# First attention: two pairs of PSUM banks that swap roles each turn, two buffers for the values, and another order in the last two turns

### What does this kernel compute?

```python
q = proj(hidden_states, Wq)
k = proj(hidden_states, Wk)
v = proj(hidden_states, Wv)
q = q * beta
scores = jnp.einsum('bhqd,bhkd->bhqk', q, k) / np.sqrt(HEAD_DIM)
scores = jnp.where(causal, scores, jnp.finfo(scores.dtype).min)
attn = jax.nn.softmax(scores, axis=-1)
out = jnp.einsum('bhqk,bhkd->bhqd', attn, v)
out = out.transpose(0, 2, 1, 3).reshape(b, s, D_MODEL)
return jnp.einsum('bsd,ed->bse', out, Wo)
```

### What was edited?

Banks 4/5 and 6/7 become two pairs that alternate by the parity of the chunk: keys of a chunk go into the pair that the values of the chunk before have left, queries, values and the attended output into the other pair. The values get two buffers in SBUF. Within a turn the queries now stand ahead of the output projection. In the last two turns the values of chunk 7 move from turn 6 into turn 7, and the transposes of turn 6 stand ahead of an output projection. ScalarE copies the values without the wait for the attended output, and copies the queries ahead of the projected output. On VectorE, odd turns from turn 1 on have 8 table units in place of 10 and the even ones 11 in place of 9, and four of them stand ahead of the sums in turns 2, 4 and 6 (before: two, in even turns).

```diff
-        v_sb = at("v_sb", o, [NP_, D], F32); o += 4096
+        v_sb = at("v_sb", o, [2, NP_, D], F32); o += 8192
...
-        UNITS_TURN = [9] + [10, 9] * (IN_TURNS - 1) + [0]
+        UNITS_TURN = [9] + [8, 11] * (IN_TURNS - 1) + [0]
...
+        def even(c):
+            return 4 if c % 2 == 0 else 6
+        def k_bank(c):
+            return even(c - 1)
+        def q_bank(c):
+            return even(c)
+        def v_bank(c):
+            return even(c) if c < NCA - 1 else even(c - 1)
+        def o_bank(c):
+            return even(c + 1) if c >= NCA - 2 else even(c)
+        def y_bank(c):
+            return even(NCA - 1) if c >= NCA - 2 else even(c + 1)
...
             def keys(c):
                 pe.wait_ge(x_hi, c + 1)
                 pe.wait_ge(x_lo, c + 1)
-                project(1, 6, k_done)
+                if c:
+                    pe.wait_ge(v_copied, 2 * c)
+                project(1, k_bank(c), k_done)
             def queries(c):
-                pe.wait_ge(k_copied, 2 * c + 2)
-                project(0, 6, q_done)
+                if c >= 2:
+                    pe.wait_ge(ot_hi, 2 * c - 2)
+                    pe.wait_ge(ot_lo, 2 * c - 2)
+                project(0, q_bank(c), q_done)
             def values(c):
+                if c == NCA - 1:
+                    pe.wait_ge(y_copied, 2 * c - 2)
+                else:
+                    pe.wait_ge(q_copied, 2 * c + 2)
...
-            def turn(i, first=False, last=False):
+            def turn(i):
                 scores(i)
-                if not first:
-                    pe.wait_ge(ot_hi, 2 * i)
-                    pe.wait_ge(ot_lo, 2 * i)
-                if not last:
-                    keys(i + 1)
-                if not first:
+                keys(i + 1)
+                queries(i + 1)
+                if i:
                     out_project(i - 1)
-                if not last:
-                    queries(i + 1)
                 prob_transposes(i)
-                if not last:
-                    if not first:
-                        pe.wait_ge(y_copied, 2 * i)
-                    values(i + 1)
+                values(i + 1)
                 attend(i)
...
-            pe.wait_ge(v_copied, 2)
-            turn(0, first=True)
-            for i in range(1, NCA - 1):
+            for i in range(NCA - 2):
                 turn(i)
-            turn(NCA - 1, last=True)
-            pe.wait_ge(ot_hi, 2 * NCA)
-            pe.wait_ge(ot_lo, 2 * NCA)
+            scores(NCA - 2)
+            keys(NCA - 1)
+            queries(NCA - 1)
+            prob_transposes(NCA - 2)
+            out_project(NCA - 3)
+            attend(NCA - 2)
+            scores(NCA - 1)
+            values(NCA - 1)
+            out_project(NCA - 2)
+            prob_transposes(NCA - 1)
+            attend(NCA - 1)
             out_project(NCA - 1)
...
             def turn(i):
                 act.wait_ge(s_done, i + 1)
-                if not first:
+                if i:
                     split_out(i - 1)
-                if not last:
+                if i < NCA - 1:
                     copy_keys(i + 1, 0)
                     copy_keys(i + 1, 1)
+                else:
+                    copy_values(i)
                 if i in begun_in_turn:
                     convert(2 * begun_in_turn[i] + 1)
                 exps(i)
-                if not first:
-                    copy_y(i - 1, stored=not second)
-                if not last:
+                if i < NCA - 1:
                     copy_queries(i + 1)
+                if i and i != NCA - 2:
+                    copy_y(i - 1, stored=i > 1)
                 copy_prob(i)
-                if not last:
-                    if split:
-                        split_x(i + 2)
+                if i == NCA - 2:
+                    copy_y(i - 1)
                 if i - 1 in made_in_turn:
                     table_high(made_in_turn[i - 1])
-                if not last:
-                    act.wait_ge(pv_done, 2 * i + 2)
+                if i < NCA - 2:
+                    split_x(i + 2)
                     copy_values(i + 1)
...
-                early = 0 if i in begun_in_turn or last else 2
+                early = 4 if i and i in made_in_turn else 0
```

More of the change, by code:

```diff
@@ L584, in values @@
                         for a, b in PASSES:
-                            mm = nc.tensor.matmul(PS[:, 4 + t, :], xs[a][:, k, t * P:(t + 1) * P], w_sb[2][b][:, k, :],
+                            mm = nc.tensor.matmul(PS[:, v_bank(c) + t, :], xs[a][:, k, t * P:(t + 1) * P], w_sb[2][b][:, k, :],
                                                   start=(n == 0), stop=(n == 3 * KD - 1))
@@ L613, in attend @@
             def attend(c):
-                pe.wait_ge(q_copied, 2 * min_next(c) + 2)
+                if c == NCA - 2:
+                    pe.wait_ge(q_copied, 2 * c + 4)
+                elif c == 0:
+                    pe.wait_ge(k_copied, 2 * c + 4)
+                elif c < NCA - 1:
+                    pe.wait_ge(y_copied, 2 * c)
                 pe.wait_ge(v_copied, 2 * c + 2)
@@ L619, in attend @@
                         e, r = h // 4, h // 2 % 2
-                        mm = nc.tensor.matmul(PS[32 * (h % 4):32 * (h % 4) + 32, 6 + t, e * P:(e + 1) * P],
-                                              v_sb[:, t, h * HD0:(h + 1) * HD0], probT[:, t, 8 * r + 2 * e + h % 2, :],
+                        mm = nc.tensor.matmul(PS[32 * (h % 4):32 * (h % 4) + 32, o_bank(c) + t, e * P:(e + 1) * P],
+                                              v_sb[:, c % 2, t, h * HD0:(h + 1) * HD0], probT[:, t, 8 * r + 2 * e + h % 2, :],
                                               start=True, stop=True, skip_group_check=True)
@@ L625, in out_project @@
             def out_project(c):
-                if not (isinstance(c, int) and c == NCA - 1):
-                    pe.wait_ge(v_copied, 2 * c + 4)
+                pe.wait_ge(ot_hi, 2 * c + 2)
+                pe.wait_ge(ot_lo, 2 * c + 2)
+                if c < NCA - 2:
+                    pe.wait_ge(k_copied, 2 * c + 6)
+                elif c == NCA - 1:
+                    pe.wait_ge(y_copied, 2 * c)
                 for e in range(KD):
-                    out = PS[:, 4 + e // 2, (e % 2) * CA:(e % 2 + 1) * CA]
+                    out = PS[:, y_bank(c) + e // 2, (e % 2) * CA:(e % 2 + 1) * CA]
                     n = 0
@@ L637, in out_project @@
                         mm.then_inc(wo_done, 1)
-            def min_next(c):
-                return c + 1 if not isinstance(c, int) else min(c + 1, NCA - 1)
-            def turn(i, first=False, last=False):
+            def turn(i):
                 scores(i)
-                if not first:
-                    pe.wait_ge(ot_hi, 2 * i)
-                    pe.wait_ge(ot_lo, 2 * i)
-                if not last:
-                    keys(i + 1)
-                if not first:
+                keys(i + 1)
+                queries(i + 1)
+                if i:
                     out_project(i - 1)
-                if not last:
-                    queries(i + 1)
                 prob_transposes(i)
-                if not last:
-                    if not first:
-                        pe.wait_ge(y_copied, 2 * i)
-                    values(i + 1)
+                values(i + 1)
                 attend(i)
@@ L974, in copy_keys @@
                     for h in range(4):
-                        src = PS[32 * h:32 * h + 32, 6 + bank, (e % 2) * CA:(e % 2 + 1) * CA].rearrange("p (b t) -> p b t", b=BC)
+                        src = PS[32 * h:32 * h + 32, k_bank(c) + bank, (e % 2) * CA:(e % 2 + 1) * CA].rearrange("p (b t) -> p b t", b=BC)
                         ins = nc.scalar.copy(kbd[32 * h:32 * h + 32, e, :, (h % 2) * S:(h % 2 + 1) * S], src)
@@ L982, in copy_queries @@
                     nc.scalar.copy(qT[:, 2 * bank:2 * bank + 2, :].rearrange("p a b -> p (a b)"),
-                                   PS[:, 6 + bank, :]).then_inc(q_copied, 1)
+                                   PS[:, q_bank(c) + bank, :]).then_inc(q_copied, 1)
             def copy_values(c):
@@ L988, in copy_values @@
                     act.wait_ge(v_done, 2 * c + t + 1)
-                    nc.scalar.copy(v_sb[:, t, :], PS[:, 4 + t, :]).then_inc(v_copied, 1)
+                    nc.scalar.copy(v_sb[:, c % 2, t, :], PS[:, v_bank(c) + t, :]).then_inc(v_copied, 1)
             def split_x(c):
@@ L1017, in split_out @@
                     nc.scalar.copy(oT[0][:, :, t * P:(t + 1) * P],
-                                   PS[:, 6 + t, :].rearrange("p (e q) -> p e q", e=KD)).then_inc(ot_hi, 1)
+                                   PS[:, o_bank(c) + t, :].rearrange("p (e q) -> p e q", e=KD)).then_inc(ot_hi, 1)
             def copy_y(c, stored=True):
@@ L1025, in copy_y, with turn @@
                     nc.scalar.copy(yc[:, 2 * bank:2 * bank + 2, :].rearrange("p a b -> p (a b)"),
-                                   PS[:, 4 + bank, :]).then_inc(y_copied, 1)
```

(30 more changed lines are left out.)

### What did one profiled run look like?

How to read it: one execution, slowest core, us unless ns; L and a number is a source line. 1 busy time by engine, 2 the same in 40 slices (tenths; PEclk the granted TensorE clock), 3 DMA queues, 4 the chain that set the end, 5 groups by cost and what they waited for, 6 DMA issues and landing times.

```text
span 959.4 us, 13459 instructions
## 1 busy us (share of the span) xinstructions
PE 867.2 (90%) x5382; PEld 727.2 (76%) x5382; DVE 678.8 (71%) x814; ACT 357.6 (37%) x673; POOL 12.4 (1%) x15
## 2 busy tenths in 40 slices
PE   2879999999869999999989999999995799896997
PEld 2769888988757888788867888888784344685996
DVE  5698979979847997888876887444443574775764
ACT  5366565666453312121221212222221010674553
POOL 1100000000000000000000000000001000000000
PEclk9999999999969999999998999999997799897999
DMA  7002112020316001010000101005526603521000
GB/s 271 23 6 73 45 40 62 23 78 2 130 63 258 17 16 33 1 33 16 16 17 17 52 0 56 1 0 234 183 109 234 248 1 152 242 89 44 1 0 22
DMA packets 23760, 69.77 MB, mean 73 GB/s; under 512 B 2848, under 2 KB 11424, under 8 KB 21152
## 3 DMA queue, kind: packets, MB, share of 16 engines
q1 hardware_dynamic: 23232, 67.52, 19.2%
q0 software_dynamic: 480, 1.57, 0.4%
HBM read 55.98 MB, written 13.11 MB: 72 GB/s over the span
## 4 chain that ended last, share of the span: by engine, by line
PE 83%; DVE 7%; ACT 5%; DMA 3%; issue 2%; POOL 0%; SPq 0%; DVEq 0%; ACTq 0%
PE PS L701 24%; PE PS L719 11%; PE PS L564 10%; PE PS L829 6%; PE PS L914 5%; PE PS L585 5%; PE PS L633 4%; PE PS L767 4%; PE PS L926 2%; PE PS L877 2%; PE PS L608 1%; PE PS L599 1%; PE PS L620 1%; DMA h_dram<-h_tile 1%; ACT kbd L976 1%
## 5 line engine op out<-in xcount | busy, mean ns | idle before, releaser
L701 PE MATMUL PS<-ys,wtabA 128*128 (+1 forms) x576 | 136.5, 393 | 6.9 <-DVE wtabA L1335 5.1
L701 PEld LDWEIGHTS PS<-ys,wtabA 128*128 128x128 f32 x576 | 109.2, 190 | 30.7 <-issue 7.0
L564 PE MATMUL PS<-xs,w_sb 128*128 128x256 f32 x768 | 99.8, 292 | 36.1 <-DVE xs L1347 17.0
L564 PEld LDWEIGHTS PS<-xs,w_sb 128*128 128x128 f32 x768 | 97.4, 200 | 38.0 <-issue 20.8
L1081 ACT ACTIVATE sg<-PS 128x512 f32<-128x512 f32 x44 | 26.3, 599 | 212.7 <-PE PS L701 212.7
L701 PE MATMUL PS<-ys,wtabB 128*128 (+1 forms) x384 | 89.7, 389 | 0.0
L701 PEld LDWEIGHTS PS<-ys,wtabB 128*128 128x128 f32 x384 | 72.1, 188 | 15.0
L1463 DVE TENSOR_TENSOR hf<-sg,PS 128x512 f32<-128x512 f32 x44 | 30.3, 690 | 62.3 <-ACT sg L1081 34.7
L719 PE MATMUL PS<-hs,wtabA 128*128 128x512 f32 x288 | 69.2, 389 | 0.0
L719 PEld LDWEIGHTS PS<-hs,wtabA 128*128 128x128 f32 x288 | 54.1, 188 | 11.2
L976 ACT COPY kbd<-PS 32x256 f32<-32x256 f32 x128 | 46.5, 363 | 34.2 <-PE PS L564 32.7
(11 more groups left out here) (204 smaller groups left out, 1430.8 us busy)
## 6 DMA issues: line engine op xcount, KB each, us to landing
idx_raw<-in_idx SPq DMA_DIRECT2D x22, 384.0 KB, 3.2
w_raw<-in_w SPq DMA_DIRECT2D x5, 1024.0 KB, 5.9
xr<-in_xT SPq DMA_DIRECT2D x8, 512.0 KB, 4.0
y_dram<-yc SPq DMA_DIRECT2D x8, 512.0 KB, 3.7
y_raw<-y_dram SPq DMA_DIRECT2D x4, 1024.0 KB, 8.3
x<-in_xT SPq DMA_DIRECT2D x1, 4096.0 KB, 16.0
wq_sb<-in_wq SPq DMA_DIRECT2D x2, 2048.0 KB, 7.5
h_dram<-h_tile SPq DMA_DIRECT2D x16, 256.0 KB, 2.0
```

The source lines that it names most:

```text
L564: mm = nc.tensor.matmul(out, w_sb[w][a][:, k, e * P:(e + 1) * P], xs[b][:, k, :], start=(n == 0), stop=(n == 3 * KD - 1))
L701: mm = nc.tensor.matmul(PS[:, 4 + 2 * p + q, :], w[a][:, q * D + k * P:q * D + (k + 1) * P], ys[b][:, k, bass.ds(c * CF, CF)], start=(n == ...
```

### How long did it take before?

| | before |
|---|---|
| median of 3 runs | 963.88 us |
| the profiled execution's own time | 961.26 us |
| its span | 959.4 us |
| PE (TensorE) busy | 867.2 us (90%) |
| DVE (VectorE) busy | 678.8 us (71%) |
| ACT (ScalarE) busy | 357.6 us (37%) |
| DMA | 73 GB/s on average |
| mean granted TensorE clock | 0.964 |

### Did it help?

Run time went down by 1.1%.

The changed kernel takes 953.04 us, the median of four executions (951.66 to 957.43), against 963.85 us for the kernel before (963.56 to 963.98): a ratio of 0.9892, 95% interval 0.9861 to 0.9924. A second comparison gave 953.2 against 962.14 us, 0.9909 (0.9875 to 0.9943). The profiled execution of the changed kernel took 957.43 us, the slowest of its four, while the one of the kernel before took 961.26 us; so the two traces differ by less than the medians, 3.8 us in their spans.

What follows compares the result with a forecast made beforehand. TensorE sets the pace in the first attention, with VectorE limiting once both bank waits go. Gains at the start, in turns 2 to 5 and turn 7, with turn 6 level or losing, sum to 5 to 9 us: 957.0 us, 953.5 to 960.5.

Steps and rivals of the forecast that it cites:

- all four terms: First attention: start 1.0 us; turns 2 to 5 8.3 less 4.2; turn 6 nothing or 0.8 lost; turn 7 1 to 3.
- VectorE gives back about 2.1 us in each even turn, and odd turns fit in 28.5 us: Even turns of the first attention: 0.9 us for the first half's normalising, 1.2 us for next keys; odd turns 28.5 us.
- Turns 2 to 5 lose 8.3 us and give back 4.2: Middle turns: four bank waits of 2.07 us go, 8.3 in all; VectorE costs 2 x 2.1 = 4.2 us.
- The start gains 1.0 us, since VectorE has nine units behind the first softmax: Start of the first attention: 1.0 us gained; most of 6.6 us of key-copy waits turns into waits for VectorE.
- Turn 6 gains nothing or loses 0.8 us, turn 7 gains 1 to 3 us: Turn 6: 6 us gap before transposes; turn 7: half clock expected, work fills 2.07 and 4.6 us gaps, softmax chain remains.
- In all 5 to 9 us, likeliest 7, for 957.0 us with a range of 953.5 to 960.5: Whole kernel: total gain and time; faster by over 0.2% with chance 0.92, within 0.2% with 0.04.
- VectorE, nearly full, might stretch every turn and halve the clock again and again, for 967 us: Strongest way to be slower: VectorE stretches every turn, TensorE's gaps halve the clock, about 967 us; slower had chance 0.04.

Runs made afterwards that it cites:

- trace of 951.88 us: The changed kernel, unaltered, measured a second time: 953.2 us (951.88 to 956.1); its profiled execution is the one of 951.88 us.

### Why the prediction named the right cause and missed the size

**The main cause of the gain is that the keys no longer wait for the attended output's bank.** With that wait alone put back into the changed kernel it took 961.79 us where the kernel before took 962.14 us (ratio 0.9992, interval 0.9971 to 1.0012) and the changed kernel 953.2 us. Before, each turn from 1 to 6 had a gap of 2.07 us ahead of the keys (in turn 7 ahead of the output projection), and turns 4 and 5 together took 61.16 us; after, they take 58.80 us, and with the wait put back 61.25 us. The Trainium skill (Perfetto Trace Analysis, Optimization Strategy) says that a gap which repeats on the engine that should be saturated can mean that there is too little SBUF or PSUM for the next tile, and names the number of buffers. The trace agrees with it: 2.07 us in each of seven turns, and gone with another pair of banks.

The prediction had this cause, and also had VectorE as the next limit. What failed is its sum: all four terms were mis-sized, in part in opposite directions, and the range left out how far executions lie apart. The gain by stretch, in us, against the trace before (bounds are the starts of the scores):

| stretch | forecast | trace of 957.43 us | trace of 951.88 us |
|---|---|---|---|
| to turn 2 | 1.0 | -0.16 | 2.88 |
| turns 2 to 5 | 4.1 | 6.11 | 6.20 |
| turn 6 | -0.8 to 0 | -1.41 | -1.41 |
| turn 7 | 1 to 3 | 0.20 | 0.20 |
| sum, to the feed-forward layer | 5 to 9 | 4.74 | 7.87 |
| later layers | no term | -0.94 | 1.43 |

- *VectorE gives back about 2.1 us in each even turn, and odd turns fit in 28.5 us.* Right. Odd turns took 28.44 us. An even one took 30.37 us, 1.93 us more: a wait of 1.04 us of the next keys for the low half of x that VectorE makes for them, where I had 1.2, and the other 0.9 us around the transposes, which wait for the probabilities. The cause was shown as well: with the table units spread as before, the middle turns took 28.45 us and the kernel 943.04 us. So the change's own re-spread of VectorE's work gives back 10.2 us, more than the 8.9 us that the whole change gained in that comparison. In another comparison, where the kernel before took 964.28 us, it took 948.15 us with the old place of the early units (those ahead of the softmax sums) but the new number of units per turn, and 951.19 us with the old numbers but the new place.
- *Turns 2 to 5 lose 8.3 us and give back 4.2.* Mis-sized: they gained 6.1 and 6.2 us. Of that, 1.5 us is no wait that was removed: in the one trace before, the keys of turn 3 ran partly at half clock, and this turn took 32.08 us where its neighbours took 30.57.
- *The start gains 1.0 us, since VectorE has nine units behind the first softmax.* The mechanism was right: the keys of turn 1 waited 3.7 and 2.35 us in the two traces after, and not at all with two of these units moved ahead of the sums. The size was not, and turn 1's own gap of 2.07 us, which went with the others, had no term: these keys started 1.33 us earlier in one trace, which half clock in the same turn took back (their product and that of the queries took 13.23 us for 11.74), and 71.86 - 68.98 = 2.88 us earlier in the other.
- *Turn 6 gains nothing or loses 0.8 us, turn 7 gains 1 to 3 us.* This step failed. Turn 6 lost 1.4 us (31.98 for 30.57 us from scores to scores): the gap of 6.0 us was foreseen, but 3.67 us for the transposes and 7.15 us for the output projection at half clock cost more than I charged. Turn 7 gained 0.2 us (34.47 for 34.67 us from scores to the feed-forward layer). Its transposes start 14.67 us after its scores in both traces, because the softmax sets that time; the 5.74 us of values and 5.91 us of output projection put in there took no time away. The transposes then ran at full clock (2.23 for 3.68 us), but the clock halved a little later, and the last output projection took 8.67 for 7.96 us. The old order of the two turns, in the changed kernel, took 952.87 us: with the re-spread units the new order is worth nothing. With the units as before, the new order's two turns took 63.11 us, against 66.45 in the changed kernel and 65.24 before; the old order was not run there.
- *In all 5 to 9 us, likeliest 7, for 957.0 us with a range of 953.5 to 960.5.* This step failed too: the medians differ by 10.8 us. The terms as stated give 5.3 to 8.1 us. That the first attention gained 7.87 us in one trace after is luck, since too little for turns 2 to 5 and the start stands against too much for turns 6 and 7; in the other it gained 4.74 us. What lies beyond was no term of it: the later layers, which the change does not touch, took 671.97 us before and 672.9 and 670.5 us after. I put a sum drawn from one execution, of 961.26 us, straight onto a median of 963.88 us, and gave it 3.5 us on either side, while executions of the changed kernel alone spread over 5.8 us. The second comparison (953.2 against 962.14 us) has the gain at 8.9 us, its interval (5.5 to 12.0 us) holds 7; the first has it at 7.3 to 13.4 us. The 2.9 us between 7.87 and 10.8 us are 1.4 us in the later layers and 2.6 us by which the median before lies above its trace, less 1.2 us for the same after.
- *VectorE, nearly full, might stretch every turn and halve the clock again and again, for 967 us.* Of the middle turns it stretched the even ones alone, and none of the turns 2 to 5 ran at half clock in either trace after.

How long an execution takes goes with the granted clock. Executions with a mean granted clock of 0.967 took 958.68 and 959.15 us before and 951.66 to 954.47 us after (five, four of them below 952), some 7 us apart. But the median clock of thirteen executions before was 0.963 and that of eight after 0.967, and the medians of the times lie 8.9 and 10.8 us apart. Whether the change itself raised the clock, by leaving fewer gaps, is not shown.

### What carries over to other kernels?

When a bank wait is removed, an engine that had slack inside the wait can become the next limit: sum its work turn by turn before moving any of it, since here the moved table units cost 10.2 us and were better left. Filling a gap with work taken from the neighbouring turn helps only as far as that turn does not need it as filler: here a gap of 4.6 us in turn 7 became one of 6.0 us in turn 6, or of 3.8 us with the units left as they were. A sum read from one trace is no sharper than the spread of executions, which here was 5.8 us for the changed kernel and 7.9 us for the one before. A total that comes out right does not show that its terms were: hold each against its own stretch of the trace.

### What did the runs show of the hardware that was not expected?

The same gap need not cost the same clock. The 2.40 us before the transposes of turn 0 were followed by full clock in the 957.43 us execution (16 transposes in 2.23 us) and by half clock in the 951.88 us one (3.10 us, granted clock 0.50 from 55 to 57 us). Before the change, seven gaps of 2.07 us in a row left the clock full except in turn 3, where the granted clock was 0.50 from 134 to 136 us and the keys took 7.49 us for 5.98. In the trace before, turns 3 and 4:

```profile
133.00 7.49 PE L564 MATMUL PS<-xs,w_sb 128*128 128x256 f32 x48 [2.07 <-ACT oT L1017]
...
165.08 5.99 PE L564 MATMUL PS<-xs,w_sb 128*128 128x256 f32 x48 [2.07 <-ACT oT L1017]
```

With the old wait put back into the changed kernel, five gaps of 2.12 us and one of 3.43 us all left the keys at full clock (11.74 or 11.75 us for keys and queries). The Trainium skill (TensorE: Matmul & The Clock Gate, What's actually happening) knows two levels, 1.2 and 2.4 GHz. The trace agrees: whole stretches show 0.50 or 1.00, and values in between only in windows where it changes.

Executions of one kernel spread more than the four of the kernel before had shown (963.56 to 963.98 us): in the second comparison thirteen of them lay between 958.68 and 966.54 us. The longer ones had the lower mean granted clock: the three at 0.959 took 965.99 to 966.54 us, the two at 0.967 took 958.68 and 959.15 us.
